# A cross-network kernel on one core: fused splits and products, sums by a DMA, a shorter ring

## The chip, the cores and the metric

The kernel runs on one core of one Trainium2 chip. The metric is the device time of one execution in microseconds (us). In this document TensorE is PE in the rows (its weight loads PEld), VectorE DVE, ScalarE ACT, GpSimd POOL and SyncE SP.

## What is computed

A compressed interaction network of three layers, for 512 examples, 39 fields and 16 values d per field. Each layer takes all products of a field of x with a row of h, and multiplies them with a weight matrix. The first half of a layer's result is the next layer's h, the second half (of the last layer all of it) goes to the output, summed over d.

```python
h = x                                    # x: (512, 39, 16)
for i, (W, b) in enumerate(zip(Ws, bs)):  # each W ends in L = 128
    z = jnp.einsum('bfd,bgd->bfgd', x, h)
    cur = relu(jnp.einsum('bfgd,fgl->bld', z, W.reshape(39, h.shape[1], L)) + b[None, :, None])
    if i != n - 1:
        h, direct = cur[:, :L // 2], cur[:, L // 2:]
    else:
        direct = cur
    outs.append(direct)
return jnp.concatenate(outs, axis=1).sum(-1)   # (512, 256)
```

## The kernel before

The 16 values of d are independent until the last sum, and the kernel goes through them one by one: a chunk is one d with all 512 examples as columns. The products of a layer are laid on 128 partitions in tiles of 512 columns: 7 tiles in layer 0 (which uses the symmetry of x with itself), 20 in layers 1 and 2. Two tiles make a **group** (GROUP, L34); layer 0 has 4 groups, layers 1 and 2 have 10 each.

An iteration has 24 groups, in the order of STEPS (L59): places 0 to 9 are layer 1 of chunk i (A_LAST is place 9), 10 to 13 the last four groups of layer 2 of chunk i-1 (B_LAST), 14 to 17 layer 0 of chunk i+1 (C_LAST), 18 to 23 the first six groups of layer 2 of chunk i. Iterations run from -1 to 16; iterations 1 to 12 are in a loop of two each, the others are written out. The groups of iteration -1 and those of layers 1 and 2 in iteration 0 use unsplit weights in fp32.

VectorE makes each group's products (`make`, L355, the instruction is L384): x from SBUF times h from PSUM. How a tile then goes through TensorE is written in MIX (L48) for each group as (split on VectorE, split on GpSimd, native):

- A **native** tile is multiplied in fp32 (weights wn), which TensorE runs as two matmuls in a row.
- A **split** tile is rounded to fp32r by ScalarE (zh, `round_products`, L472); the rest zl = z - zh is made by GpSimd (`split_products`, L593) or VectorE (`split`, L397, whose products lie in the PSUM buffer zv). TensorE then runs three fp32r matmuls: zh with wh and zh with wl (the high passes), zl with wh (the low pass).

In `group` (L640) TensorE's matmuls of a group are sorted by kind: WHOLE (native) first, then HIGH, then LOW, and each kind waits for what makes it: z_made, zh_ready, and vect_split or pool_split. A group's last matmul raises group_used. Before `make` writes z it waits until the group RING = 12 places back is used; `round_products` waits the same way with HIGHS = 8. Each engine takes its instructions in order.

ScalarE also reads the accumulators (`relu_out`, L474, `relu_last`, L489): behind group 17 (at its place 22) accumulator 0, which gives h1 for the next iteration's groups 0 to 9 and a half of direct01; at place 16 accumulator 1, which gives h2; at place 20 accumulator 2, which gives direct2. GpSimd adds direct01 to sum01 behind its split of group 1 (`add_first`, L607) and direct2 to sum2 at place 21 (`add_last`, L600). SyncE loads the x tiles of later chunks as soon as the products that used the old ones are made (L277 to L301).

## Time and profile before

| | us |
|---|---|
| median of 3 runs | 562.1 |
| lowest and highest | 561.92, 562.78 |
| the profiled execution's own time | 562.94 |
| its span in the profile | 561.1 |

The profile shows one execution. Its span begins with the first and ends with the last instruction; the 1.8 us between span and time lie around it. In the rows, "x4" is a run of four instructions that are shown as one, from the first one's start to the last one's end; neighbours of different width can be merged in it under the first one's form. "[0.57 <-ACT zh L472]" is idle time of that engine before the row, and what ended it. Matmul durations are modelled and overlap, so their starts are what can be used.

### The profile page before, as it was taken

The page shows a single profiled execution, that of the slowest core. Times are in us where ns is not written, and L with a number is a line of the kernel's source. Part 1 is how long each engine was busy: PE and PEld are TensorE (multiplying, and loading weights), DVE is VectorE, ACT ScalarE, POOL GpSimd, SP SyncE. Part 2 cuts the span into 40 slices and gives each one's busy share as a digit, 9 for nine tenths or more (in the row PEclk, how much of TensorE's full clock was granted, in tenths as well). Part 3 has the DMA queues.
Part 4 walks back from the last instruction along what each step waited for, and adds up shares of the span by engine and source line. Part 5 has one row for each costly group of instructions (what it writes and reads, how often), then busy time and mean ns, then how long its engine had stood idle before and what let it go on. Part 6 is the DMA issues. An engine that isn't in the chain of part 4 may idle for free.

```text
span 561.1 us, 7890 instructions
## 1 busy us (share of the span) xinstructions
PE 554.2 (99%) x2013; PEld 377.5 (67%) x2013; DVE 534.9 (95%) x484; ACT 389.7 (69%) x517; POOL 514.8 (92%) x336
## 2 busy tenths in 40 slices
PE   8989999999999999999999999999999999999997
PEld 3445676766767767677677677776676766767665
DVE  4679999999999999999999999999999999999985
ACT  2354686967769686786967769586786967768553
POOL 2287999999999999999999999999999999999995
PEclk9999999999999999999999999999999999999999
DMA  8994992936729185491927639194581927630001
GB/s 334 423 413 178 425 418 98 355 152 238 285 86 371 65 322 201 179 344 47 364 113 267 257 109 375 40 349 175 204 319 72 369 84 285 220 127 23 2 1 37
DMA packets 21103, 122.41 MB, mean 218 GB/s; under 512 B 2400, under 2 KB 3552, under 8 KB 8928
## 3 DMA queue, kind: packets, MB, share of 16 engines
q1 hardware_dynamic: 21088, 122.24, 57.3%
q8 instruction: 6, 0.10, 0.1%
q14 instruction: 9, 0.07, 0.0%
HBM read 121.70 MB, written 0.52 MB: 218 GB/s over the span
## 4 chain that ended last, share of the span: by engine, by line
PE 92%; DMA 5%; DVE 1%; issue 1%; ACT 0%; SPq 0%; DVEq 0%; ACTq 0%
PE acc L694 92%; DMA xr<-in_xr_rows 5%; DVE z L384 1%; ACT zh L472 0%; DVE zv L384 0%; DVE zh L394 0%; DVE sum L444 0%; PE acc L731 0%; SPq L315 0%; SPq L314 0%; SPq L313 0%; PE h_in L731 0%; SPq L273 0%; ACT xr L551 0%; DVEq L380 0%
## 5 line engine op out<-in xcount | busy, mean ns | idle before, releaser
L593 POOL TENSOR_TENSOR zl<-z,zh 128x512 fp32r<-128x512 f32 (+1 forms) x273 | 460.8, 1724 | 17.8 <-ACT zh L472 16.5
L384 DVE TENSOR_TENSOR z<-xb,h_in 128x1024 f32<-128x1024 f32 x259 | 304.8, 1214 | 11.4 <-issue 5.0
L472 ACT ACTIVATE zh<-z 128x512 fp32r<-128x512 f32 (+1 forms) x273 | 214.6, 796 | 105.1 <-DVE z L384 90.8
L694 PE MATMUL acc<-zh,wh 128*128 128x512 f32 x546 | 280.4, 518 | 1.5 <-DVE zh L394 1.5
L694 PE MATMUL acc<-zh,wl 128*128 128x512 f32 x500 | 196.5, 393 | 0.0
L694 PE MATMUL acc<-zl,wh 128*128 128x512 f32 x531 | 179.5, 394 | 0.0
L694 PE MATMUL acc<-z,wn 128*128 128x512 f32 x334 | 170.3, 591 | 0.0
L694 PEld LDWEIGHTS acc<-zh,wh 128*128 128x128 f32 x546 | 102.6, 188 | 58.8 <-issue 25.7
L694 PEld LDWEIGHTS acc<-zh,wl 128*128 128x128 f32 x500 | 94.0, 188 | 55.1 <-issue 40.6
L694 PEld LDWEIGHTS acc<-zl,wh 128*128 128x128 f32 x531 | 99.4, 188 | 24.0 <-POOL zl L593 0.6
L472 ACT ACTIVATE zh<-zv 128x1024 fp32r<-128x1024 f32 (+1 forms) x91 | 87.2, 958 | 35.2 <-DVE zv L384 32.9
L397 DVE TENSOR_TENSOR zl<-zv,zh 128x1024 fp32r<-128x1024 f32 x76 | 93.0, 1223 | 0.4
L384 DVE TENSOR_TENSOR zv<-xb,h_in 128x1024 f32<-128x1024 f32 x61 | 74.7, 1224 | 0.6
L694 PEld LDWEIGHTS acc<-z,wn 128*128 128x128 f32 x334 | 62.7, 188 | 14.2
L384 DVE TENSOR_TENSOR z<-xr,x3p 128x1024 f32<-128x1024 f32 (+1 forms) x34 | 40.6, 1198 | 3.9 <-DMA xr<-in_xr_rows 3.8
L482 ACT ACTIVATE h_in<-acc,bias 64x512 f32<-64x512 f32 x62 | 40.3, 650 | 4.2 <-PE acc L694 3.0
L694 PE MATMUL acc<-z,xb 128*128 128x512 f32 (+2 forms) x78 | 35.1, 600 | 0.6 <-DVE xb L420 0.3
L580 POOL TENSOR_TENSOR wl<-xb,wh 128x128 fp32r<-128x128 f32 (+1 forms) x23 | 12.5, 578 | 21.6 <-ACT wh L460 21.4
L384 DVE TENSOR_TENSOR zv<-xr,x3p 128x1024 f32<-128x1024 f32 (+1 forms) x30 | 28.7, 956 | 0.1
L694 PEld LDWEIGHTS acc<-z,xb 128*128 128x128 f32 (+2 forms) x78 | 14.2, 189 | 20.9 <-issue 19.7
L486 ACT ACTIVATE direct<-acc,bias 64x512 f32<-64x512 f32 x30 | 20.6, 685 | 0.8
L607 POOL TENSOR_TENSOR sum<-sum,direct 128x512 f32<-128x512 f32 x15 | 19.5, 1301 | 0.0
(36 smaller groups left out, 85.1 us busy)
## 6 DMA issues: line engine op xcount, KB each, us to landing
xb<-in_x_rows SPq DMA_DIRECT2D x80, 1024.0 KB, 5.2
xr<-in_xr_rows SPq DMA_DIRECT2D x15, 1024.0 KB, 5.2
xr<-in_xr_rows SPq DMA_DIRECT2D x16, 768.0 KB, 4.4
x<-in_x_rows SPq DMA_DIRECT2D x16, 256.0 KB, 3.6
xb<-in_w SPq DMA_DIRECT2D x2, 768.0 KB, 12.1
xr<-in_xr_rows SPq DMA_DIRECT2D x2, 512.0 KB, 5.2
xb<-in_w SPq DMA_DIRECT2D x2, 512.0 KB, 10.2
xb<-in_w0a SPq DMA_DIRECT2D x1, 448.0 KB, 5.0
```

The costliest lines, as they stand in the source:

```text
L384: dve.tensor_tensor(to, xs[0:rw, t0:t0 + n, :], h[layer][0:rw, :].unsqueeze(1).to_broadcast([rw, n, B]), ALU.mult).then_inc(z_made, 1)
L397: dve.tensor_tensor(zl[0:rw, slot, :, :], zv[0:rw, :, :], zh[0:rw, zh_at(i, s):zh_at(i, s) + 2, :].bitcast(F32), ALU.subtract).then_inc(ve ...
L472: act.activation(zh[0:rw, zh_at(i, s):zh_at(i, s) + k, :], src, ACT.Copy).then_inc(zh_ready, 1)
L482: act.activation(h[layer + 1][half * H:(half + 1) * H, :], acc[layer][0:H, :], ACT.Relu, bias=bias[0:H, layer:layer + 1]).then_inc(h_ready ...
L486: act.activation(direct, acc[layer][H:L, :], ACT.Relu, bias=bias[H:L, layer:layer + 1]).then_inc(acc_read[layer], 1)
L580: pool.tensor_tensor(wl[:, at:at + many, :], stage[:, s0:s0 + many, :], wh[:, at:at + many, :].bitcast(F32), ALU.subtract).then_inc(w_spli ...
L593: pool.tensor_tensor(zl[0:rw, slot, 0:p, :], z[0:rw, slot, 0:p, :], hi.bitcast(F32), ALU.subtract).then_inc(pool_split, 1)
L607: pool.tensor_tensor(sum01[:], sum01[:], direct01[:], ALU.add).then_inc(added01, 1)
L694: mm = pe.matmul(into[:], w, zz, start=first and m == 0, stop=last and m == len(parts) - 1)
```

## The change

Seven things change together.

1. In layer 2, groups 3 and 7 (places 21 and 11) go from one split and one native tile to two split tiles, both split on GpSimd.
2. From iteration 1 on, VectorE makes the products of places 1 and 2, 5 and 6, 18 and 19, 21 and 22 by one instruction each (128x2048). It waits for what both need: with the ring, for the group eight places back from the second.
3. GpSimd splits the groups of places 2 and 3, 6 and 7, 8 and 9, 12 and 13, 18 and 19 by one instruction each (three tiles, 128x1536), once the second is rounded.
4. RING is 8. The buffer zh has two tiles in each of its eight places, where every second place had one.
5. The two adds on GpSimd go. direct01 and direct2 lie in one tile, sum01 and sum2 in another, and GpSimd issues one DMA with accumulation an iteration, behind its split of group 1. ScalarE waits for its landing (summed) before it overwrites direct01 or direct2.
6. TensorE's order in a group is HIGH, WHOLE, LOW. The native tile has no wait of its own where a high pass goes before it.
7. GpSimd's iterations 1 and 2 are written out ahead of its loop.

```diff
-RING = 12
+RING = 8
-       2: [PP, PN, VV, PN, PP, PN, VV, PN, PN, PS]}
+       2: [PP, PN, VV, PP, PP, PN, VV, PP, PN, PS]}
-WHOLE, HIGH, LOW = range(3)
+TOGETHER = (1, 5, 18, 21)
+HIGH, WHOLE, LOW = range(3)
+SPLIT_TOGETHER = (2, 6, 8, 12, 18)
...
-            def make(i, s, par):
+            def make(i, s, par, many=1):
...
-                over = groups_over(i, s)
+                over = groups_over(i, s + many - 1)
...
-                    to = z[0:rw, slot, 0:n, :]
+                    to = z_rows[0:rw, GROUP * slot:GROUP * slot + n, :]
...
-                                  ALU.mult).then_inc(z_made, 1)
+                                  ALU.mult).then_inc(z_made, many)
...
-                    make(i, s, par)
+                    both = not (isinstance(i, int) and i < 1)
+                    if both and s in TOGETHER:
+                        make(i, s, par, 2)
+                    elif not (both and s - 1 in TOGETHER):
+                        make(i, s, par)
...
-                act.wait_ge(added2, i)
+                act.wait_ge(summed, 16 * i)
...
+                if s - 1 in SPLIT_TOGETHER:
+                    assert mix(i, s - 1) == PP and slot > 0
+                    p, slot, many = p + GROUP, slot - 1, 2
                 pool.wait_ge(zh_ready, rounded_over(i, s))
...
-                pool.tensor_tensor(sum2[:], sum2[:], direct2[:], ALU.add).then_inc(added2, 1)
...
-                pool.tensor_tensor(sum01[:], sum01[:], direct01[:], ALU.add).then_inc(added01, 1)
...
+                    if due:
+                        pool.dma_start(sums[:], direct[:], accum_op=ALU.add).then_inc(summed, 16)
...
-                        if kind == WHOLE:
+                        if kind == HIGH:
+                            pe.wait_ge(zh_ready, rounded_over(i, s))
+                        elif kind == WHOLE and m == 0:
                             pe.wait_ge(z_made, groups_over(i, s))
-                        elif kind == HIGH:
-                            pe.wait_ge(zh_ready, rounded_over(i, s))
+                        elif kind == WHOLE:
+                            pass
```

**GpSimd across the loop's turn**, places 21, 22, 23 and then 1, 2, 3 of the next iteration. Before:

```order
L593 TENSOR_TENSOR zl<-z,zh 128x512 [waits zh_ready]
L600 TENSOR_TENSOR sum2<-sum2,direct2 128x512 [waits added2,acc2_read]
...
L593 TENSOR_TENSOR zl<-z,zh 128x1024 [waits zh_ready]
...
L593 TENSOR_TENSOR zl<-z,zh 128x512 [waits zh_ready]
...
L593 TENSOR_TENSOR zl<-z,zh 128x512 [waits zh_ready]
...
L607 TENSOR_TENSOR sum01<-sum01,direct01 128x512 [waits added01,acc0_read]
...
L593 TENSOR_TENSOR zl<-z,zh 128x1024 [waits zh_ready]
...
L593 TENSOR_TENSOR zl<-z,zh 128x512 [waits zh_ready]
```

And in the changed kernel, from place 21 too:

```order
L606 TENSOR_TENSOR zl<-z,zh 128x1024 [waits zh_ready]
...
L606 TENSOR_TENSOR zl<-z,zh 128x1024 [waits zh_ready]
...
L606 TENSOR_TENSOR zl<-z,zh 128x512 [waits zh_ready]
...
L606 TENSOR_TENSOR zl<-z,zh 128x512 [waits zh_ready]
L624 DMA sums<-direct 128x1024
...
L606 TENSOR_TENSOR zl<-z,zh 128x1536 [waits zh_ready]
...
L606 TENSOR_TENSOR zl<-z,zh 128x512 [waits zh_ready]
```

The split of place 21 has two tiles, the two adds are gone, a DMA follows the split of place 1, and places 2 and 3 are one split of three tiles.

**VectorE at places 17 to 22**, in the first of the loop's two iterations; zv products are those that VectorE splits itself. Before:

```order
L384 TENSOR_TENSOR zv<-xr,x3p 128x512 [waits vect_split]
L380 REGISTER_ALU [waits h2_ready,x_in1_0]
L384 TENSOR_TENSOR z<-xb1,h_in2 128x1024 [waits group_used]
...
L384 TENSOR_TENSOR z<-xb1,h_in2 128x1024 [waits group_used]
L394 TENSOR_TENSOR zh<-zv,zh 32x512 [waits zh_ready]
...
L384 TENSOR_TENSOR zv<-xb1,h_in2 128x1024 [waits vect_split]
...
L384 TENSOR_TENSOR z<-xb1,h_in2 128x1024 [waits group_used]
L397 TENSOR_TENSOR zl<-zv,zh 128x1024 [waits zh_ready]
...
L384 TENSOR_TENSOR z<-xb1,h_in2 128x1024 [waits group_used]
```

And in the changed kernel:

```order
L392 TENSOR_TENSOR zv<-xr,x3p 128x512 [waits vect_split]
L388 REGISTER_ALU [waits h2_ready,x_in1_0]
L392 TENSOR_TENSOR z<-xb1,h_in2 128x2048 [waits group_used]
...
L402 TENSOR_TENSOR zh<-zv,zh 32x512 [waits zh_ready]
...
L392 TENSOR_TENSOR zv<-xb1,h_in2 128x1024 [waits vect_split]
...
L392 TENSOR_TENSOR z<-xb1,h_in2 128x2048 [waits group_used]
L405 TENSOR_TENSOR zl<-zv,zh 128x1024 [waits zh_ready]
```

The pair 18 and 19 stands ahead of the split of place 17 as both products did before, and the pair 21 and 22 now stands ahead of the split of place 20.

## Rows read from the trace of the kernel before

**Rows 1.** The page: busy us, share of the span, and instructions of each engine.

```profile
PE 554.2 (99%) x2013; PEld 377.5 (67%) x2013; DVE 534.9 (95%) x484; ACT 389.7 (69%) x517; POOL 514.8 (92%) x336
```

**Rows 2.** A stretch: PE, PEld, DVE, ACT, POOL busy us; clock, DMA share, GB/s.

```profile
195.00:228.00 33.00, 33.00 (x126) 23.29 (x124) 32.90 (x31) 24.78 (x32) 32.34 (x21) 1.00 0.60 222
```

**Rows 3.** Timeline of ScalarE: start us, duration us, engine, line, operation, tiles, [idle before].

```profile
206.47 0.60 ACT L500 ACTIVATE x3p<-x 128x512 f32<-128x512 f32 x1
...
236.19 1.33 ACT L482 ACTIVATE h_in<-acc,bias 64x512 f32<-64x512 f32 x2
...
239.97 0.60 ACT L500 ACTIVATE x3p<-x 128x512 f32<-128x512 f32 x1
```

**Rows 4.** Who waited for whom: us in total, times, longest us.

```profile
PEld acc L694 <- ACT zh L472: 16.9, 70, 0.2
...
PEld acc L694 <- POOL zl L593: 0.6, 2, 0.4
```

**Rows 5.** Timeline of ScalarE behind TensorE's group 17 of an iteration.

```profile
244.80 1.33 ACT L482 ACTIVATE h_in<-acc,bias 64x512 f32<-64x512 f32 x2 [0.22 <-PE acc L694]
...
246.86 1.58 ACT L472 ACTIVATE zh<-z 128x1024 fp32r<-128x1024 f32 x2
```

**Rows 6.** Groups of instructions by form; the columns are count, busy us, mean ns.

```profile
L384 DVE TENSOR_TENSOR z<-xb,h_in 128x1024 f32<-128x1024 f32 x259 | 304.8, 1214 | 11.4 <-issue 5.0 <-ACT h_in L530 4.1 <-DMA xb<-in_x_rows 1.7
...
L593 POOL TENSOR_TENSOR zl<-z,zh 128x1024 fp32r<-128x1024 f32 x106 | 254.0, 2402 | 14.2 <-ACT zh L472 12.9
L593 POOL TENSOR_TENSOR zl<-z,zh 128x512 fp32r<-128x512 f32 x167 | 212.8, 1294 | 3.6 <-ACT zh L472 3.6
...
L472 ACT ACTIVATE zh<-z 128x1024 fp32r<-128x1024 f32 x106 | 112.2, 1059 | 91.8 <-DVE z L384 87.9 <-PE acc L694 3.2
...
L384 DVE TENSOR_TENSOR zv<-xr,x3p 128x512 f32<-128x512 f32 x15 | 10.3, 689 | 0.0
```

**Rows 7.** Timeline of GpSimd, from an iteration's end into the next.

```profile
248.00 4.90 POOL L593 TENSOR_TENSOR zl<-z,zh 128x1024 fp32r<-128x1024 f32 x3
252.86 1.29 POOL L607 TENSOR_TENSOR sum<-sum,direct 128x512 f32<-128x512 f32 x1
254.12 7.25 POOL L593 TENSOR_TENSOR zl<-z,zh 128x1024 fp32r<-128x1024 f32 x4
```

**Rows 8.** Timeline of all engines, at TensorE's group 2.

```profile
257.05 0.42 PEld L694 LDWEIGHTS acc<-zl,wh 128*128 128x128 f32 x2
```

**Rows 9.** Timeline of TensorE's matmuls around an fp32 tile (z,wn, in two halves).

```profile
212.47 1.02 PE L694 MATMUL acc<-z,wn 128*128 128x512 f32 x2
...
213.56 0.40 PE L694 MATMUL acc<-zh,wl 128*128 128x512 f32 x1
213.79 0.40 PE L694 MATMUL acc<-zl,wh 128*128 128x512 f32 x1
```

**Rows 10.** Timeline of VectorE; later rows: group 17's split, group 20's product.

```profile
222.91 4.60 DVE L384 TENSOR_TENSOR z<-xb,h_in 128x1024 f32<-128x1024 f32 x4
...
240.71 0.68 DVE L394 TENSOR_TENSOR zh<-zv,zh 32x512 fp32r<-32x512 f32 x1
241.43 1.23 DVE L384 TENSOR_TENSOR zv<-xb,h_in 128x1024 f32<-128x1024 f32 x1
```

**Rows 11.** Timeline of TensorE: group 11's last matmul, and group 17's only one.

```profile
237.11 0.40 PE L694 MATMUL acc<-zl,wh 128*128 128x512 f32 x1
...
244.37 0.62 PE L694 MATMUL acc<-zh,wh 128*128 128x512 f32 x2
```

**Rows 12.** Timeline of SyncE: one load's issue in the steady part.

```profile
207.27 0.33 SPq L273 DMA_DIRECT2D x<-in_x_rows  x1
```

**Rows 13.** Timelines of VectorE, GpSimd and the weight loads in iteration 15.

```profile
537.63 2.35 DVE L384 TENSOR_TENSOR z<-xb,h_in 128x1024 f32<-128x1024 f32 x2 [2.17 <-issue]
...
540.08 4.90 POOL L593 TENSOR_TENSOR zl<-z,zh 128x1024 fp32r<-128x1024 f32 x3 [0.46 <-ACT zh L472]
...
542.54 0.30 PEld L694 LDWEIGHTS acc<-zl,wh 128*128 128x128 f32 x2 [0.39 <-POOL zl L593]
```

More of the change, by code:

```diff
@@ L120, in zh_at @@
     slot = (groups_over(i if isinstance(i, int) else STEADY, s) - 1) % HIGHS
-    return slot // 2 * 3 + slot % 2 * 2
+    return GROUP * slot
 SPLIT, NATIVE = {}, {}
@@ L214, in cin_kernel @@
         zl = sb("zl", [P, RING, GROUP, B], F32R)
[L215 removed]
+        zh = sb("zh", [P, HIGHS * GROUP, B], F32R)
         wh = sb("wh", [P, len(SPLIT), L], F32R)
@@ L218, in cin_kernel @@
         wn = sb("wn", [P, len(NATIVE), L], F32)
-        direct01 = sb("direct01", [P, B], F32)
-        direct2 = sb("direct2", [P, B], F32)
-        sum01 = sb("sum01", [P, B], F32)
-        sum2 = sb("sum2", [P, B], F32)
+        direct = sb("direct", [P, 2, B], F32)
+        sums = sb("sums", [P, 2, B], F32)
+        direct01, direct2, sum01, sum2 = direct[:, 0, :], direct[:, 1, :], sums[:, 0, :], sums[:, 1, :]
         bias = sb("bias", [P, 3], F32)
@@ L229, in cin_kernel @@
         zv = pb("zv", [P, 2, B])
+        z_rows = z[:].rearrange("p s k b -> p (s k) b")
+        zl_rows = zl[:].rearrange("p s k b -> p (s k) b")
         stage = xb[1][:].rearrange("p t (a l) -> p (t a) l", l=L)
@@ L359, in make @@
                 rw, n, slot = P, tiles_of(layer, g), slot_of(i, s)
-                over = groups_over(i, s)
+                over = groups_over(i, s + many - 1)
+                if many > 1:
+                    assert slot + many <= RING and n == GROUP == tiles_of(layer, g + 1) and STEPS[s + 1] == (layer, g + 1, off)
+                    assert mix(i, s)[0] == mix(i, s + 1)[0] == 0
+                    n = many * GROUP
                 if layer == 0 and isinstance(i, int) and i < 0 and g == 0:
@@ L364, in make @@
                 elif layer == 0:
-                    dve.wait_ge(xr_in[g // XLOAD], 16 * (i + 2))
+                    for q in range(g // XLOAD, (g + many - 1) // XLOAD + 1):
+                        dve.wait_ge(xr_in[q], 16 * (i + 2))
                     if g == 0:
@@ L370, in make @@
                     nth = (i + off) // 2 if isinstance(i, int) else (i + off - (par + off) % 2) // 2
-                    dve.wait_ge(x_in[(par + off) % 2][g // XLOAD], 16 * (nth + 1))
+                    for q in range(g // XLOAD, (g + many - 1) // XLOAD + 1):
+                        dve.wait_ge(x_in[(par + off) % 2][q], 16 * (nth + 1))
                     if g == 0:
@@ L404, in iteration @@
                 for s in steps_of(i):
-                    make(i, s, par)
+                    both = not (isinstance(i, int) and i < 1)
[3 more added lines that the diff above has]
+                        make(i, s, par)
                     if mix(i, s)[0]:
-                        split_after[s + (2 if s == C_LAST else 1)] = s
+                        split_after[s + (1 if s != C_LAST else 0 if isinstance(i, int) and i < 1 else 2)] = s
                     if s in split_after:
@@ L411, in iteration @@
                     split(i, s)
-            dve.memset(sum01[:], 0.0).then_inc(cleared, 1)
-            dve.memset(sum2[:], 0.0).then_inc(cleared, 1)
+            dve.memset(sums[:], 0.0).then_inc(cleared, 1)
             folded, first = stage_at(0, 0), STEP[0, 0]
@@ L476, in relu_out @@
                 act.wait_ge(group_used, group)
-                if layer == 1:
-                    act.wait_ge(added01, i + 1)
+                if layer == 1 and not (isinstance(i, int) and i < 1):
+                    act.wait_ge(summed, 16 * i)
                 if h_free is not None:
@@ L611, in iteration @@
                 for s in steps_of(i):
+                    due = s == 1 and not (number and i < 1)
+                    if due:
+                        pool.wait_ge(acc_read[0], i + 1)
+                        pool.wait_ge(acc_read[1], i)
+                        if number and i == 1:
+                            pool.wait_ge(added01, 1)
+                            pool.wait_ge(added2, 1)
+                        else:
+                            pool.wait_ge(acc_read[2], i - 1)
+                            pool.wait_ge(summed, 16 * (i - 1))
                     split_products(i, s)
-                    if s == 1 and not (number and i < 1):
-                        add_first(i - 1)
-                    if s == B_LAST + LAG[2] + 1 and not (number and (i < 1 or i == D - 1)):
-                        add_last(i)
+                    if due:
+                        pool.dma_start(sums[:], direct[:], accum_op=ALU.add).then_inc(summed, 16)
             pool.memset(direct2[:], 0.0).then_inc(blank_ready, 1)
@@ L629, in _ @@
             split_weights(2, W2_ORDER, SPLIT_GROUPS[0] + SPLIT_GROUPS[1])
-            with pool.Fori(0, (D - 4) // 2) as pair:
+            iteration(1)
+            iteration(2)
+            with pool.Fori(1, (D - 4) // 2) as pair:
                 iteration(2 * pair + 1)
@@ L722, in _ @@
             pe.wait_ge(ident_in, 16)
-            pe.wait_ge(added01, D + 1)
+            pe.wait_ge(added01, 2)
             for k in range(B // P):
@@ L727, in _ @@
             for n in range(2):
-                pe.wait_ge(added2, D + 1 + n)
+                pe.wait_ge(added2, 3 + n)
                 for k in range(half_rows):
```

29 lines of the change are left out of this document (10 added, 19 removed).

## The prediction

> **What bounds the kernel now.** Four engines are shown busy for 92 to 99% or so of the span, ScalarE for 69% [rows 1], so shares alone decide nothing. I read next the stretches of the steady part [rows 2]: VectorE is busy 32.90 us of 33.00, GpSimd 32.34, and the clock is granted in full (1.00, so the 2.4 GHz level), so no step below changes it. The length of an iteration comes from the same ScalarE copy one iteration apart, 206.47 and 239.97: 33.50 us [rows 3]. Then who waits: TensorE's weight loads wait for a GpSimd split twice in the whole run (0.6 us); their 70 waits for a rounding are at most 0.2 us, which I take for part of the turn from an fp32 tile to fp32r ones [rows 4]; ScalarE waits 0.22 us for TensorE before it makes h1 [rows 5]. So **TensorE sets the pace**, its matmuls follow each other without a hole, and, as I read it, VectorE is held to that pace at one place: the rounding of group 22 stands behind the reading of accumulator 0 in ScalarE's queue. In steady state I number the groups of an iteration 0 to 23 as STEPS does: 0 to 9 layer 1, 10 to 13 the tail of layer 2, 14 to 17 layer 0, 18 to 23 layer 2.
>
> The slack that matters is on the chain behind that reading. Group 17 ends at 244.77; ScalarE, which waited for it, starts at 244.80 on h1 and at 246.86 on the rounding of group 22, which takes 1.06 [rows 5, 6]. GpSimd starts the split of group 22 at 248.00, does 22, 23 and 1 in 4.90, adds sum01 at 252.86, and starts group 2 at 254.12 [rows 7]. With 2.40 for that split [rows 6] it ends at 256.52; TensorE loads the weights of group 2's low passes at 257.05 [rows 8]. **0.5 us are spare**, and the change works on both sides of them.
>
> **TensorE.** A split tile is three fp32r matmuls 0.23 us apart (213.56 to 213.79), so 0.69. From the first half of an fp32 tile's matmul (212.47) to the second matmul of the following tile (213.56) are 1.09; less one fp32r matmul, the fp32 tile costs 0.86 [rows 9]. A swap saves 0.17. Group 11 is swapped in 16 iterations and group 21 in 15: 31 x 0.17 = **5.3 us less**, 0.34 an iteration, and a TensorE floor of 33.50 - 0.34 = 33.16. High passes first: the fp32 tile still stands between fp32r ones, once per group, so the turn between types is neither added nor lost. At worst it costs 0.2 (the longest wait of [rows 4]) at each of 9 such groups once more, 1.8 an iteration, or it vanishes, 1.8 gained; I take 0 since the count of turns is the same. The group now starts on the rounding instead of the product; the cover is the 0.2 of [rows 4].
>
> **VectorE.** A product of 128x1024 takes 1.21 us alone, but four in a row take 4.60, 1.13 each [rows 6, 10]. From 0.69 for 512 columns and 1.21 for 1024, the fixed part is 0.16, so 2048 columns take 2.26 and a pair saves 0.08 against two in a row: 0.3 an iteration. The splits of groups 0, 4 and 20 stand one product further from their rounding, which can only help. Its floor falls to 33.2 or less: enough, not more.
>
> **GpSimd, amount.** 1.29 for one tile, 2.40 for two: 1.11 a tile and 0.18 fixed [rows 6]. Per iteration: two more tiles +2.2, five fused splits -5 x 0.14 (in a row the fixed part shows as 0.14) = -0.7, two adds -2.5, and the issue of one DMA, X. It is busy 32.34 of 33.00, so 32.8 of an iteration [rows 2]: 32.8 - 1.0 + X = 31.8 + X. For X under 1.3 the amount fits under 33.16.
>
> **GpSimd, order.** Here it does not fit. Between the rounding of group 22 and the low passes of group 2 stand now: 22, 23, 1, the DMA, and one split of three tiles for 2 and 3. Group 2's low parts come 1.11 later for the third tile, 1.26 earlier for the add (252.86 to 254.12), X later for the DMA; TensorE gets there 0.17 sooner. Spare: 0.5 - 1.11 + 1.26 - 0.17 - X = **0.5 - X**.
>
> X is in no row. The lower bound is SyncE's issue of a load, 0.33 [rows 12], which leaves descriptors to hardware; GpSimd's instruction that goes, an add over the same partitions, costs 1.26; the longest it does in an iteration is 2.40 [rows 6]. I take **X = 0.8**, half way between the issue and the add, since it is an issue on that slower engine. The Trainium skill, DMA: Bandwidth & Descriptors, section Latency and other measured facts, gives about 1 us to first byte for a GpSimd DMA because its cores emit the descriptors; by it the sum below would be 2.8 us more. No row here shows it.
>
> **ScalarE and the ring.** h1 needs accumulator 0 read at group 22's place, behind the rounding of 21. The products of 21 and 22 are now one instruction, and 21 has two tiles to round. How early can it be? The pair 18/19 may not start before group 11 is used (19 - 8), where a ring of twelve asked for group 7. A group ends 0.40 behind the start of its last matmul (244.37 and 244.77 for group 17), so group 11, whose last starts at 237.11, ends at 237.51 [rows 5, 11]. From there: the pair 0.03 + 2.26, the split of group 17 0.71, product 20 1.27, the pair 21/22 0.03 + 2.26 [rows 10] = 6.56; rounding 21 takes 1.09 more: 7.65. Group 17 ends 244.77 - 237.51 = 7.26 after group 11. So ScalarE turns to accumulator 0 **0.4 us later** than now. With this the wait on group 2's low passes is X + 0.4 - 0.5 = **0.7 us an iteration**, and an iteration lasts 33.16 + 0.7 = 33.9. It comes in iterations 2 to 15: 14 x 0.7 = 9.8.
>
> The DMA's own time hides: DMA engines are busy 60% [rows 2], and the next writer of direct, ScalarE at place 16, comes 16.8 us behind the place of the DMA (252.86 less one iteration, to 236.19) [rows 3, 7]. Its 0.5 MB stand beside 222 GB/s x 33.5 us = 7.4 MB [rows 2]. The loads that SyncE issues behind products wait up to one product longer, for data used most of an iteration later.
>
> **The end.** In iteration 15 the chain from h2 is bare: products from 537.63, split of group 18 from 540.08, and TensorE already waits 0.39 for it [rows 13]. Now both products come together at 539.9, both roundings are needed (1.06 + 0.53), and the split takes 3.51: 539.9 + 1.65 + 3.51 = 545.1 against 540.08 + 2.40 = 542.5, 2.6 more; the swap of group 11 just ahead is lost in it, 0.2. In iteration 16 groups 12 and 13 are split at once behind a two-tile group 11: about 0.6 more. **3.4 us.** Start: two of GpSimd's splits of weights are 128 columns wider, a quarter of a tile's 1.11 each, 0.6 together; iteration 0's TensorE work on fp32 weights (no split needed) hides it, and 0.6 is what it costs if not.
>
> **Sum.** -5.3 + 9.8 + 3.4 = **+7.9 us**. The profiled execution took 562.94 (span 561.1, 1.8 around it), 0.8 above the median of 562.1. So 570.8 for such a run, and 570.0 as a median.
>
> **Rivals.** (1) *The issue is nearly free and the spare time holds:* X + 0.4 at most 0.5, or ScalarE not late and X under 0.5. Then no wait: -5.3 + 3.4 = -1.9, 560.2; with half of the end's cost, 559. For it: SyncE's 0.33; decides from X = 0.2 (or 0.6 if ScalarE isn't late), where 14 waits of 0.13 eat the 1.9. Against: even the plainest instruction of GpSimd pays a fixed part of 0.14 to 0.18, and this one describes 128 rows on both sides. The Trainium skill, same page, section Anatomy of one DMA, lists descriptor generation as small and the dispatch as about 50 ns; by it X is near 0.05 and this rival is the result. No row here bears it out. (2) *It lands between*: waits of 0.05 to 0.2 give back what TensorE gains, 561 to 563. (3) *The issue costs more than the add:* up to X = 2.4, a wait of 2.3: 32.2 - 1.9 = +30, 592. The amount of GpSimd (31.8 + 2.4 = 34.2) is not yet the limit then, its order is. (4) *The change is not what it says:* VectorE's pairs save nothing, its floor stays near 33.5; then 0.3 x 14 = 4 us of the gain go, hidden under the wait of my forecast.
>
> **Chances.** Forecast (waits of 0.3 to 1.2 an iteration, 564 to 577) 0.60, rival 1 0.22, rival 2 0.10, rival 3 0.08; rival 4 changes none of them. The range, 559 to 577, takes in rival 1 and X up to the add's 1.26 (a wait of 1.16: 16.2 - 1.9 = +14.3, 576.4). Faster by over 0.2% 0.22, within 0.2% (about what a measurement of this kernel tells from no change) 0.10, slower 0.68.
>
> **What would show it.** In the changed trace: TensorE's weight loads wait for GpSimd at group 2, some 14 times, 0.7 us each; the iteration is 33.9 long; h1's reading starts 0.4 us later behind group 17 than the 0.03 now; VectorE waits for group_used before the pair 18/19; the DMA row on GpSimd shows X as the gap between the split of group 1 and the three-tile one. I am wrong if that gap is under 0.3 us, if the three-tile split is not near 3.5 us, if the waits sit at other groups (12 and 18 have less than 1 us spare too), or if the end shows no wait at group 18.

## The result, and the profile after

| | before | after |
|---|---|---|
| median of the runs | 562.0 us (561.6 to 562.8) | 573.2 us (572.6 to 573.5) |
| span of the profiled execution | 561.1 us | 571.5 us |
| after / before | | 1.0187, 95% interval 1.0173 to 1.0200 |

The change costs 11.2 us. The page of the changed kernel, busy time and share of each engine (before: [rows 1]):

```profile
PE 553.8 (97%) x2044; PEld 382.4 (67%) x2044; DVE 531.3 (93%) x423; ACT 397.7 (70%) x517; POOL 516.0 (90%) x246
```

The shares of TensorE, VectorE and GpSimd are lower than before, because the span is longer, and ScalarE's is 70% instead of 69%: nothing became a new limit by its amount, something waits. Who waited for whom (before: [rows 4]):

```profile
PEld acc L706 <- POOL zl L606: 28.1, 52, 3.2
...
PE acc L706 <- POOL zl L606: 11.7, 18, 2.8
...
DVE z L392 <- PE acc L706: 8.2, 14, 4.2
```

TensorE's weight loads waited 0.6 us for GpSimd's splits before, and 28.1 now. Not all of that is lost, as each such wait holds a gap that is there anyway. By the lengths of TensorE's groups 10.8 us are lost at group 2 in iterations 2 to 15, 3.1 in iteration 1, and 4.7 at groups 18 and 19 of iteration 15. The third row is mostly the ring of eight: before the pair 18/19 VectorE waits some 0.3 us for a used group in each iteration; the longest, 4.2, is in iteration 15 and is the wait for h2. Where TensorE's wait sits, its timeline of weight loads at group 2 of iteration 7 tells (this is the place of [rows 8]; TensorE waits there in each of the iterations 2 to 15, 0.72 to 0.96 us):

```profile
259.80 0.19 PEld L706 LDWEIGHTS acc<-zh,wl 128*128 128x128 f32 x1
260.90 0.30 PEld L706 LDWEIGHTS acc<-zl,wh 128*128 128x128 f32 x2 [0.91 <-POOL zl L606]
```

Some 0.2 of these 0.91 are the usual gap; from end to end of its last matmul the group takes 2.14 where the same group takes 1.39 elsewhere, so the wait is 0.75 here. What stands ahead of it on GpSimd, from its timeline (before: [rows 7]):

```profile
251.59 4.91 POOL L606 TENSOR_TENSOR zl<-z,zh 128x1024 fp32r<-128x1024 f32 x3 [0.62 <-ACT zh L482]
256.44 0.87 POOL L624 DMA_DIRECT2D sums<-direct  x1
257.05 19.01 POOL L606 TENSOR_TENSOR zl<-z,zh 128x1536 fp32r<-128x1536 f32 x7
```

Splits of groups 22, 23 and 1, the issue of the adding DMA, then the joined split of groups 2 and 3, first of seven without a gap. And ahead of that, TensorE's group 17 and ScalarE's reading of accumulator 0 (before: [rows 11] and [rows 5]):

```profile
247.57 0.62 PE L706 MATMUL acc<-zh,wh 128*128 128x512 f32 x2
```

```profile
247.44 1.06 ACT L482 ACTIVATE zh<-z 128x1024 fp32r<-128x1024 f32 x1 [1.23 <-DVE z L392]
248.41 1.31 ACT L492 ACTIVATE h_in<-acc,bias 64x512 f32<-64x512 f32 x2
```

The first of the two matmuls of 247.57 is group 17's and ends at 247.97. ScalarE sits idle 1.23 for a product, rounds group 21, and turns to the accumulator at 248.41: 0.44 behind the group, where it was 0.04.

The steady iteration, from the same ScalarE copy one iteration apart (before: [rows 3]):

```profile
208.26 0.60 ACT L510 ACTIVATE x3p<-x 128x512 f32<-128x512 f32 x1
...
242.05 0.60 ACT L510 ACTIVATE x3p<-x 128x512 f32<-128x512 f32 x1
```

That is 33.79 us, where it was 33.50. Less the wait of 0.75 it is 33.04, what TensorE would need.

The end, as windows of two us in iteration 15 (columns as in [rows 2]), and TensorE's timeline at group 18:

```profile
550.00:552.00 2.00, 0.28 (x1) 0.28 (x2) 2.00 (x3) 1.82 (x2) 2.00 (x2) 0.96 0.00 0
552.00:554.00 2.00, 2.00 (x5) 1.46 (x5) 2.00 (x2) 1.41 (x2) 2.00 (x2) 0.50 0.01 4
554.00:556.00 2.00, 2.00 (x6) 0.98 (x5) 1.97 (x3) 1.30 (x2) 2.00 (x2) 0.68 0.00 0
```

```profile
551.73 1.13 PE L706 MATMUL acc<-zl,wh 128*128 128x512 f32 x2 [2.80 <-POOL zl L606]
```

TensorE idles 2.80 us, and then works on with a granted clock of 0.50, that is at 1.2 GHz: five matmuls in two us, where the window from 556 to 558 has ten. By its length group 18 loses 3.5, and group 19 another 1.2 by the clock. How much of the 3.5 is the clock, the twelfth run shows: there TensorE idles the same 2.80 with the clock at 1.00, and group 18 loses 3.1. So the clock costs 0.4 and 1.2, 1.6 together.

Where the 10.4 us between the two profiled spans lie, by the ends of TensorE's groups in both traces, beside the same parts of the forecast's sum:

| | forecast | measured |
|---|---|---|
| to the end of group 0 of iteration 2 | -0.3 | +1.4 |
| the 13 iterations from there | +4.7 | +4.2 |
| the rest of iteration 15, and 16 | +3.6 | +4.8 |

The +1.4 of the start has three parts. 0.5 lie ahead of iteration 0, where executions differ anyway: group 17 of iteration -1 ends between 15.0 and 16.7 us in the traces of the changed kernel and its variants, which are alike up to there. In iteration 0 the changed kernel is 1.7 faster, because of an eighth part of the change, which the list above leaves out: in iteration 0 VectorE splits group 17 at once instead of two places later. Iteration 1 is 2.6 longer, by four waits of 0.4, 1.5, 0.4 and 0.8 at groups 2, 8, 12 and 18. The longest, at group 8:

```profile
65.45 0.30 PEld L706 LDWEIGHTS acc<-zl,wh 128*128 128x128 f32 x2 [1.61 <-POOL zl L606]
```

Followed back, this wait doesn't begin on GpSimd. The joined split of places 8 and 9 starts behind 1.02 us of idle time, as the roundings come late, and they wait for VectorE, which stands still for a load of x tiles (L268), the first one that SyncE issues behind the adding DMA:

```profile
61.92 3.48 POOL L606 TENSOR_TENSOR zl<-z,zh 128x1536 fp32r<-128x1536 f32 x1 [1.02 <-ACT zh L482]
```

```profile
58.76 2.35 DVE L392 TENSOR_TENSOR z<-xb,h_in 128x1024 f32<-128x1024 f32 x2 [2.17 <-DMA xb<-in_x_rows]
```

```profile
50.79 1.02 POOL L624 DMA_DIRECT2D sums<-direct  x1
```

```profile
51.47 0.33 SPq L268 DMA_DIRECT2D xb<-in_x_rows  x1
```

That load, by its size and its us from issue to landing, in the changed kernel, in the kernel before and in the first run below, where the adding DMA comes 4.8 us later:

```profile
xb<-in_x_rows SPq DMA_DIRECT2D x1, 1024.0 KB, 7.2
```

```profile
xb<-in_x_rows SPq DMA_DIRECT2D x1, 1024.0 KB, 4.8
```

```profile
xb<-in_x_rows SPq DMA_DIRECT2D x1, 1024.0 KB, 4.9
```

### The profile page after: what moved, and what is told of

Its sections match the earlier page's. It is cut to its first block, busy times and chain, and to the rows that moved or that the text cites. A ratio compares the mean times of both kernels' runs of the same rounds, so it can differ in the third digit from the quotient of the medians.

```text
span 571.5 us, 7741 instructions
## 1 busy us (share of the span) xinstructions
PE 553.8 (97%) x2044; PEld 382.4 (67%) x2044; DVE 531.3 (93%) x423; ACT 397.7 (70%) x517; POOL 516.0 (90%) x246
## 4 chain that ended last, share of the span: by engine, by line
PE 59%; POOL 14%; DVE 9%; issue 9%; ACT 5%; DMA 2%; DVEq 0%; SPq 0%; ACTq 0%; POOLq 0%
PE acc L706 59%; POOL zl L606 12%; DVE z L392 8%; ACT h_in L492 3%; POOL sums L624 2%; ACT zh L482 2%; DMA xb<-in_x_rows 1%; DMA xr<-in_xr_rows 1%; DVE zv L392 1%; PE acc L716 0%; DVEq L388 0%; ACTq L480 0%; DVEq L384 0%; DVE zh L402 0%; DVEq L399 0%
## 5 line engine op out<-in xcount | busy, mean ns | idle before, releaser
L606 POOL TENSOR_TENSOR zl<-z,zh 128x1536 fp32r<-128x1536 f32 (+2 forms) x197 | 488.3, 2563 | 24.9 <-ACT zh L482 24.8
L392 DVE TENSOR_TENSOR z<-xb,h_in 128x1024 f32<-128x1024 f32 (+1 forms) x199 | 301.1, 1536 | 17.2 <-PE acc L706 8.2
L482 ACT ACTIVATE zh<-z 128x1024 fp32r<-128x1024 f32 (+1 forms) x273 | 224.8, 844 | 108.2 <-DVE z L392 98.4
L706 PE MATMUL acc<-zl,wh 128*128 128x512 f32 x562 | 243.8, 495 | 11.8 <-POOL zl L606 11.7
L706 PE MATMUL acc<-zh,wh 128*128 128x512 f32 x577 | 224.9, 394 | 0.0
L706 PE MATMUL acc<-zh,wl 128*128 128x512 f32 x531 | 208.6, 393 | 0.0
L706 PEld LDWEIGHTS acc<-zl,wh 128*128 128x128 f32 x562 | 103.8, 188 | 69.4 <-POOL zl L606 28.1
L706 PE MATMUL acc<-z,wn 128*128 128x512 f32 x272 | 139.6, 594 | 0.0
L706 PEld LDWEIGHTS acc<-z,wn 128*128 128x128 f32 x272 | 51.4, 189 | 11.5
L590 POOL TENSOR_TENSOR wl<-xb,wh 128x256 fp32r<-128x256 f32 (+1 forms) x23 | 13.0, 600 | 21.4 <-ACT wh L470 21.3
L624 POOL DMA_DIRECT2D sums<-direct x15 | 13.1, 873 | 0.0
```

Source lines behind the costliest of these rows:

```text
L392: dve.tensor_tensor(to, xs[0:rw, t0:t0 + n, :], h[layer][0:rw, :].unsqueeze(1).to_broadcast([rw, n, B]), ALU.mult).then_inc(z_made, many)
L482: act.activation(zh[0:rw, zh_at(i, s):zh_at(i, s) + k, :], src, ACT.Copy).then_inc(zh_ready, 1)
L590: pool.tensor_tensor(wl[:, at:at + many, :], stage[:, s0:s0 + many, :], wh[:, at:at + many, :].bitcast(F32), ALU.subtract).then_inc(w_spli ...
L606: pool.tensor_tensor(zl_rows[:, GROUP * slot:GROUP * slot + p, :], z_rows[:, GROUP * slot:GROUP * slot + p, :], zh[:, at:at + p, :].bitcas ...
L624: pool.dma_start(sums[:], direct[:], accum_op=ALU.add).then_inc(summed, 16)
L706: mm = pe.matmul(into[:], w, zz, start=first and m == 0, stop=last and m == len(parts) - 1)
```

## The experiments

Lengths of an iteration below are taken over four iterations in the middle of a run, from the copy shown above. The lengths of waits are a group's length from end to end, less its length where it doesn't wait. "The first run" is experiment 1, and so on. All diffs are against the changed kernel, but for the tenth. The changed kernel's own numbers for comparison: 573.2 us, iteration 33.79, waits of 0.75 at group 2.

**1. The DMA one split later.**

```diff
-                    if due:
+                    if s == 3 and not (number and i < 1):
                         pool.dma_start(sums[:], direct[:], accum_op=ALU.add).then_inc(summed, 16)
```

> The changed kernel with one thing moved: the adding DMA is issued after the split of groups 2 and 3 instead of ahead of it. Theory (GpSimd's chain into group 2): its issue cost 0.89 us (257.05 to the end of the next split, less the split itself) ahead of the low passes that TensorE waits for, and the wait there is 0.74, so the wait goes and the steady iteration falls from 33.79 to 33.1 to 33.2; over 14 iterations -9 us, time about 564. Rival (the wait is VectorE's, products that come late by the pairs of products, and GpSimd would be late without the DMA too): the iteration stays at 33.7 to 33.8, time about 572.

565.9 us (ratio to before 1.0068, 1.0054 to 1.0082), iteration 33.52: nearer the theory's 564 than the rival's 572. The wait at group 2 is gone, so the DMA's issue is a real term of that chain. But 33.52 is not 33.1: TensorE now waits at group 12, 0.40 in each iteration, where the changed kernel shows none, and 0.1 at group 8. Weight loads of iteration 7 in this kernel:

```profile
271.84 0.30 PEld L706 LDWEIGHTS acc<-zl,wh 128*128 128x128 f32 x2 [0.55 <-POOL zl L606]
```

The wait at group 2 had hidden this one: while TensorE stood 0.75 there, GpSimd caught up for the joined split of 12 and 13.

This run also shows what the adding DMA did in iteration 1. Issued at 55.56 instead of 50.79, it comes when the load of x tiles is nearly done: the load lands in 4.9 us, VectorE doesn't wait for it, the wait at group 8 falls from 1.46 to 0.65, the one at group 18 is gone, and iteration 1 lasts 34.4 instead of 36.1. It is so in every trace: in the changed kernel and the six runs where the adding DMA is issued 0.4 to 1.8 us ahead of the load, the load takes 6.0 to 7.3 us and VectorE idles 0.7 to 2.6; in the other seven kernels, where it comes later or not at all, the load takes 4.8 to 5.0 and VectorE doesn't idle there.

**2. Groups 2 and 3 split apart.**

```diff
-SPLIT_TOGETHER = (2, 6, 8, 12, 18)
+SPLIT_TOGETHER = (6, 8, 12, 18)
```

> The changed kernel with group 2 split alone again (and group 3 alone), the other four joined splits kept. Theory: the third tile costs 1.11 us ahead of the low passes of group 2, more than the wait of 0.74, so the wait goes: iteration 33.1 to 33.2, time about 564. Group 3's own low passes are then the next to be looked at: their split starts after the issue and group 2's split and ends 0.2 later than now, against 1.4 us that TensorE spends on group 2. Rival (VectorE's pairs): iteration 33.7 to 33.8, time about 572.

569.6 us (1.0146, 1.0123 to 1.0170; single runs from 568.4 to 572.0), iteration 33.64: between the theory's 564 and the rival's 572. Again the wait at group 2 is gone and one of 0.4 stands at group 12. So the third tile is as good a cause as the DMA, and again the gain stops at the next place. Part of why it comes out worse than the first: the split that is not joined costs GpSimd 0.1 to 0.2 more in its unbroken row, and group 8 waits too, 0.2 in most iterations (0.1 in the first run).

**3. No pair of products 21/22.**

```diff
-TOGETHER = (1, 5, 18, 21)
+TOGETHER = (1, 5, 18)
```

> The changed kernel without the pair of products of groups 21 and 22; the other three pairs stay. Theory: the relu of h1 on ScalarE comes 0.40 us sooner, and so does all that GpSimd does behind it, so the wait at group 2 falls from 0.74 to 0.34: iteration 33.39, 14 x 0.40 = 5.6 less, time about 567.7. Rival (VectorE's pairs set it): the whole wait goes, iteration 33.1 to 33.2, time about 564. Rival (the 0.40 is no part of the chain): no change, 573.

567.5 us (1.0097, 1.0082 to 1.0113), iteration 33.42, waits of 0.36 at group 2 (0.34 expected). The theory holds, and neither rival does. ScalarE's timeline behind group 17, which ends at 245.81 here:

```profile
244.16 1.06 ACT L482 ACTIVATE zh<-z 128x1024 fp32r<-128x1024 f32 x1 [0.16 <-DVE z L392]
245.84 1.33 ACT L492 ACTIVATE h_in<-acc,bias 64x512 f32<-64x512 f32 x2 [0.62 <-PE acc L706]
```

The rounding of group 21 is done in time, ScalarE waits 0.62 for TensorE and starts 0.04 behind it, as before the change.

**4. The first three at once, with the DMA behind group 9.**

```diff
-TOGETHER = (1, 5, 18, 21)
+TOGETHER = (1, 5, 18)
...
-SPLIT_TOGETHER = (2, 6, 8, 12, 18)
+SPLIT_TOGETHER = (6, 8, 12, 18)
...
-                    if due:
+                    if s == 9 and not (number and i < 1):
```

> The changed kernel with all three: the DMA issued after group 9's split, group 2 split alone, no pair 21/22. Theory: the three costs add up to 2.4 us ahead of a wait of 0.74, so taking all away gives no more than taking the DMA or the third tile alone: TensorE's own 33.1 to 33.2, time about 564. Rival (more than one place waits, and the first one cured uncovers the next): clearly under the first two kernels, 560 or less.

659.0 us (1.172, 1.1705 to 1.1737), far from both expectations. It tells nothing of the three causes, and something else: how late the DMA may be. Its place is the cause, by GpSimd's and ScalarE's timelines of one steady iteration:

```profile
225.20 0.83 POOL L624 DMA_DIRECT2D sums<-direct  x1
```

```profile
235.03 1.33 ACT L492 ACTIVATE h_in<-acc,bias 64x512 f32<-64x512 f32 x2 [6.66 <-DMA sums<-direct]
```

ScalarE may not write direct again before the DMA has landed, so it stands 6.66 us ahead of h2, and VectorE and GpSimd behind it. The prediction's cover of 16.8 us was real at the DMA's place, and is used up eight places on. The landing itself takes 9.9 us here (median), 4.5 in the changed kernel; why it doubled stays open.

**5. The two swapped tiles put back.**

```diff
-       2: [PP, PN, VV, PP, PP, PN, VV, PP, PN, PS]}
+       2: [PP, PN, VV, PN, PP, PN, VV, PN, PN, PS]}
```

> The changed kernel with the two swapped tiles (groups 3 and 7 of layer 2, places 21 and 11) put back to one split and one native tile. Theory (chain): from group 17 through h1's relu, GpSimd and the low passes of group 2 TensorE is not the bound, so the tile at place 21 (1.56 to 1.37) costs nothing, it only eats the wait at group 2 (0.74 to 0.55), and the tile at place 11 costs its 0.20: iteration 33.99, and with iterations 0 and 16 some 2.5 to 3 us more, about 576. Rival (TensorE's work adds, whatever waits there are): iteration 34.17, 31 tiles x 0.19 = 5.9 more, about 579. Rival (GpSimd's work sets the iteration, and two tiles less give it 2.2 us): faster than 573.

569.8 us (1.0130, 1.0116 to 1.0144), iteration 33.60: the changed kernel is faster without its swap. The theory and the first rival miss; the second rival has the direction (faster than 573), but not for its reason. The theory took 0.19 off the wait of 0.75; in truth the wait falls by 0.6, to 0.14. The other 0.4 is the rounding of group 21: with one tile it takes 0.63 instead of 1.06, and ScalarE starts on accumulator 0 only 0.04 behind group 17, which ends at 247.22 here:

```profile
246.69 0.63 ACT L482 ACTIVATE zh<-z 128x512 fp32r<-128x512 f32 x1 [1.23 <-DVE z L392]
247.26 1.33 ACT L492 ACTIVATE h_in<-acc,bias 64x512 f32<-64x512 f32 x2
```

So in the changed kernel the delay of 0.40 needs both the pair and the two-tile rounding, and taking away either one removes all of it (third run and this one). The pair 18/19 also waits 0.3 for the ring of eight ahead of them; what part of the delay that is, no run shows. The rival of GpSimd's amount would have needed 2.2 less of an iteration, and it is 0.19. TensorE's own time is 33.60 - 0.14 = 33.46 without the swap, 33.04 with it: 0.42, or 0.21 for each tile.

**6. The last two iterations without pairs and joined splits.**

```diff
-                    both = not (isinstance(i, int) and i < 1)
+                    both = not (isinstance(i, int) and (i < 1 or i >= D - 1))
...
-                if p == 0 or s in SPLIT_TOGETHER:
+                last = isinstance(i, int) and i >= D - 1
+                if p == 0 or (s in SPLIT_TOGETHER and not last):
                     return
-                if s - 1 in SPLIT_TOGETHER:
+                if s - 1 in SPLIT_TOGETHER and not last:
```

> The changed kernel with no pairs and no joined splits in iterations 15 and 16 (its last two), the rest unchanged. Theory: the wait at group 18 of iteration 15 (3.5 us) falls to about 0.5, and TensorE doesn't idle long enough there for its clock to fall (0.50 for the two us from 552), which gives back the 1.2 of group 19 too; the wait of 0.97 at group 2 of iteration 15 falls to 0.2. Sum -5, time about 568. Rival (the last iterations wait for layer 1's relu, which no joining touches): no more than the 1 us at group 2, time 572.

569.4 us (1.0129, 1.0116 to 1.0142): 3.9 less, of 5 expected. The wait at group 18 falls from 3.5 to 0.7, group 19 has its full clock. TensorE at group 18 in iteration 15 of this kernel:

```profile
549.65 0.73 PE L707 MATMUL acc<-zl,wh 128*128 128x512 f32 x2 [0.40 <-POOL zl L607]
```

What was not reckoned with: the groups 12 of iterations 15 and 16 wait 0.54 each, and group 22 of iteration 15 waits 0.33, now that less is lost ahead of them.

**7. First and third together.**

```diff
-TOGETHER = (1, 5, 18, 21)
+TOGETHER = (1, 5, 18)
...
-                    if due:
+                    if s == 3 and not (number and i < 1):
```

> Both of the first and third kernel: the DMA issued after the split of groups 2 and 3, and no pair of products of groups 21 and 22. Theory: in the first kernel TensorE waited 0.40 at group 12 instead, where GpSimd arrives at the end of an unbroken row of splits that began behind h1's relu; without the pair that row begins 0.40 sooner. So neither place waits: iteration 33.04 to 33.13 (33.79 less its waits of 0.74; 33.53 less 0.40), 14 x 0.45 = 6.3 under the first kernel's 565.9: about 559.6, under the kernel before. Rival (GpSimd's row is as long as the iteration, so the wait stays at group 12 wherever it begins): 33.5, time about 565.5.

563.9 us (1.0031, 1.0018 to 1.0043), iteration 33.33 to 33.38. Between theory and rival: the wait at group 12 falls from 0.40 to about 0.3, not to nothing. One reason is that the pair cost less by then: the rounding of group 22 ends 3.54 behind group 17 in the changed kernel, 3.32 in the first, 3.15 here, so only 0.17 was left to gain of the 0.40 that the theory took. As I read it, the loop from group 17 over the relu and GpSimd's row to group 12 and back to 17 is now the iteration.

**8. The same, and the end as in 6.**

```diff
-TOGETHER = (1, 5, 18, 21)
+TOGETHER = (1, 5, 18)
...
-                    both = not (isinstance(i, int) and i < 1)
+                    both = not (isinstance(i, int) and (i < 1 or i >= D - 1))
...
-                if s - 1 in SPLIT_TOGETHER:
+                if s - 1 in SPLIT_TOGETHER and not last:
...
-                    if due:
+                    if s == 3 and not (number and i < 1):
```

> The kernel before this one, and iterations 15 and 16 without pairs and joined splits. Theory: the end gives back another 4 to 4.4 (2.8 at group 18, 1.4 at group 19 of iteration 15 as the first kernel has them), time about 555.5, 1.2% under the kernel before. Rival (the end waits for the relu): 559.

561.9 us (0.9989, 0.9976 to 1.0002), no different from before, and over both expectations. The end gave back 2.1 of the 4 expected. In the seventh run the clock had not fallen behind the wait at group 18 (2.85 by the group's length), so its 1.4 was not there to gain.

**9. No joining at all.**

```diff
-TOGETHER = (1, 5, 18, 21)
+TOGETHER = ()
...
-SPLIT_TOGETHER = (2, 6, 8, 12, 18)
+SPLIT_TOGETHER = ()
```

> The changed kernel without any joining: no pairs of products, no joined splits, the adding DMA still ahead of group 2's split. Theory (loop group 17, h1's relu, GpSimd's row of splits, low passes, group 17): against the kernel before, which has 0.5 to spare at group 2 and 1.55 at group 12 (2.34 less the 0.79 from the last low operand to the group's end): the relu 0.43 later by group 21's two-tile rounding, the add gone for the issue (-1.29 + 0.87), TensorE 0.26 sooner at group 2: spare 0.25, no wait. At group 12 another 1.11 for group 11's second tile and 0.45 of TensorE: spare about 0. Iteration 33.04 to 33.15, and no longer wait at the end: time 556 to 558. Rival (the joins are not what costs; the DMA and the relu do): above 565.

565.7 us (1.0060, 1.0046 to 1.0074), iteration 33.57. So the nine joins together cost the changed kernel 7.5 us. The time is the rival's (above 565), but not its reason, since the joins do cost. The theory's 33.1 misses by half a microsecond, and one window of an iteration says why (columns as in [rows 2]):

```profile
188.00:221.60 33.60, 33.46 (x130) 23.92 (x129) 33.45 (x32) 25.71 (x32) 33.44 (x20) 1.00 0.65 234
```

VectorE is busy for 33.45 and GpSimd for 33.44 of 33.60. TensorE's waits (0.4 at group 12, small ones at 22) are where it shows, but they are no order of work any more: there is no room left. VectorE is so full that it makes the product of group 21 late by itself, and ScalarE turns to accumulator 0 0.74 behind group 17, which ends at 245.09 here, without any pair:

```profile
244.86 1.06 ACT L482 ACTIVATE zh<-z 128x1024 fp32r<-128x1024 f32 x1 [0.22 <-PE acc L706]
245.83 1.31 ACT L492 ACTIVATE h_in<-acc,bias 64x512 f32<-64x512 f32 x2
```

Both kinds of joins are what lets the iteration go below 33.5: without pairs VectorE is busy for 33.45 us, without joined splits GpSimd for 33.44, where the changed kernel has 33.20 and 32.75 in a window of 33.80.

**10. The kernel before, with the ring of eight and the swap alone.**

```diff
-RING = 12
+RING = 8
...
-       2: [PP, PN, VV, PN, PP, PN, VV, PN, PN, PS]}
+       2: [PP, PN, VV, PP, PP, PN, VV, PP, PN, PS]}
...
-    return slot // 2 * 3 + slot % 2 * 2
+    return GROUP * slot
...
-        assert _v + _p <= 2 - STEP[_layer, _t // GROUP] % 2
...
-        zh = sb("zh", [P, HIGHS // 2 * 3, B], F32R)
+        zh = sb("zh", [P, HIGHS * GROUP, B], F32R)
```

> The kernel before with the ring of eight, the layout of the high parts that this needs, and the two swapped tiles, nothing else. Theory (the same loop): the relu 0.43 later, GpSimd one tile (1.11) more ahead of group 12, TensorE 0.38 sooner, so the 1.55 to spare at group 12 turns into a wait of 0.37, which is what the swap saves: iteration 33.5, time 562, no change. Rival (TensorE's work is the bound before, so its saving shows): iteration 33.11, time 557.

583.8 us (1.0375, 1.0360 to 1.0389), iteration 34.98. Both expectations miss, and badly. One window of 35 us:

```profile
193.00:228.00 35.00, 33.86 (x130) 23.86 (x129) 33.52 (x31) 25.72 (x32) 35.00 (x22) 1.00 0.57 210
```

GpSimd is busy for all 35.00. I had followed the chain from the relu to group 12 and never added up GpSimd. The kernel before, over one iteration:

```profile
188.00:221.50 33.50, 33.50 (x127) 23.67 (x127) 33.40 (x31) 24.96 (x33) 32.84 (x21) 1.00 0.59 219
```

32.84 and two tiles at 1.11 make 35.06, more than 33.5, whatever the order. TensorE waits at groups 22, 2 and 12 in turn (1.3, 0.25 and 0.45), and no single place is the cause. The ring of eight isn't either: in this window VectorE waits for ScalarE twice (1.4 us) and never for a used group. The two adds are 2.5 us of GpSimd's work, so with them gone the swap fits.

**11. The eighth run, with groups 12 and 13 split apart.**

```diff
-TOGETHER = (1, 5, 18, 21)
+TOGETHER = (1, 5, 18)
...
-SPLIT_TOGETHER = (2, 6, 8, 12, 18)
+SPLIT_TOGETHER = (2, 6, 8, 18)
...
-                    both = not (isinstance(i, int) and i < 1)
+                    both = not (isinstance(i, int) and (i < 1 or i >= D - 1))
...
-                if s - 1 in SPLIT_TOGETHER:
+                if s - 1 in SPLIT_TOGETHER and not last:
...
-                    if due:
+                    if s == 3 and not (number and i < 1):
```

> The kernel of the eighth run (DMA after group 3's split, no pair 21/22, the last two iterations unjoined) with groups 12 and 13 split apart. Theory: it waits 0.25 to 0.3 at group 12 in every iteration, because the joined split holds group 12's low part back by a third tile (1.11): the wait goes, iteration 33.05 to 33.1, time 561.85 - 15 x 0.28 = 557.7. Rival (GpSimd's row as a whole is the bound, and the next of its joined splits takes the wait): 561 to 562.

558.9 us (0.9934, 0.9921 to 0.9948), iteration 33.17: **faster than the kernel before by 0.66%**, and than the changed one by 14.4 us. The theory's 557.7 is 1.2 too low, and the rival's wait at the next place is small: the wait at group 12 is gone, what is left is 0.1 at group 18. Its window of one iteration:

```profile
187.20:220.30 33.10, 33.10 (x129) 23.90 (x128) 33.00 (x28) 25.57 (x32) 32.83 (x16) 1.00 0.67 238
```

Three engines are now within 0.3 us of the iteration, so this order has little left to give.

**12. Group 17's split of iteration 0 late again.**

```diff
-                        split_after[s + (1 if s != C_LAST else 0 if isinstance(i, int) and i < 1 else 2)] = s
+                        split_after[s + (1 if s != C_LAST else 2)] = s
```

> The changed kernel with VectorE's split of group 17 in iteration 0 issued two places later again, as before and as in every other iteration. In the changed kernel group 17 of iteration 0 takes 0.23 instead of 1.99, so TensorE enters iteration 1 1.22 sooner than before; but there it then waits 3.1 us (0.45, 1.46, 0.40 and 0.79 at groups 2, 8, 12 and 18), since GpSimd comes late from the weights. Theory: the 1.76 is given back in those waits, so undoing it costs nothing: 573.2, iteration 1 in 34.3 to 34.9 instead of 36.1. Rival (it is a gain of its own, and the waits of iteration 1 are measured from TensorE's arrival): 1.76 more, 575.

574.8 us (1.0232, 1.0204 to 1.0260; single runs from 573.2 to 579.3). By the ends of TensorE's groups, group 0 of iteration 1 comes 0.8 later than in the changed kernel and group 0 of iteration 2 0.9 later, though group 0 of iteration 0 came 0.5 sooner in this run; iteration 1 still lasts 36.2, as the 36.1 there. The waits of iteration 1 did not shrink, so the early split is a gain of its own, as the rival has it, of 1.3 us by these ends (1.25 of them in group 17 itself, 1.48 instead of 0.23), and not of 1.76. The whole time can't confirm its size: the runs scatter more than the effect. What the expectation says of iteration 1, that GpSimd comes late from the weights, the traces don't bear out: GpSimd is done with them at 46.25 in the changed kernel (45.79 before) and then stands idle for ScalarE's rounding. This is the changed kernel's first split of iteration 1:

```profile
49.57 1.28 POOL L606 TENSOR_TENSOR zl<-z,zh 128x512 fp32r<-128x512 f32 x1 [3.32 <-ACT zh L482]
```

Group 8's load of x tiles is issued only behind TensorE's last group of iteration 0. So in this run it too is issued 0.8 later, takes 7.3 us, and group 8 loses 1.8.

## Why the prediction came out as it did

The sign, the mechanism of the steady iteration and the time (570.0 forecast, 573.2 measured) hold. The start does not, nor does the end: they come out 2.9 us over their parts of the sum together, and the iterations between 0.5 under theirs. By its steps:

- **Spare time at group 2 and its four terms: right.** A wait of 0.7 was forecast, 0.75 is there in the middle of the run, 0.72 to 0.96 over iterations 2 to 15. The adding DMA's issue X, for which no row of before had a price, was taken at 0.8, half way between two bounds, and that it came so near is in part luck: its row lasts 0.87, and from the low parts of group 1 to those of groups 2 and 3 pass 4.35 us, 0.89 more than a joined split. Read as the forecast says, as the gap between the two splits, it is only 0.6 (the splits of group 1 and of groups 2 and 3 overlap the issue's row at both ends). The reading of accumulator 0 comes 0.40 later, as forecast, and the three-tile split takes 3.5.
- **Which half of the ScalarE delay does what: incomplete.** The working named both the pair and the two-tile rounding, added them up in a chain, and did not see that either alone would have left the delay at nothing. The runs without one of them (3 and 5) show it.
- **TensorE's saving: right in kind, small.** 0.17 a tile was forecast, and 0.21 measured; the floor is 33.04 and not 33.16. The wait is 0.05 longer than forecast, so the two errors partly cancel: 33.86 forecast, 33.79 measured.
- **VectorE's pairs: right.** With three of them the iteration falls to 33.17 (run 11), and without any VectorE is full at 33.5 (run 9); rival 4 is out.
- **GpSimd's amount: right, but not used.** The sum 31.8 + X = 32.6 agrees with 32.75 measured. That the same sum shows why the adds must leave was not said, and run 10 was mis-forecast for it.
- **The start: the step that failed.** It was put at 0 beside two tiles of TensorE saved, -0.3 together, and this part is +1.4. The cost that it weighed, GpSimd's wider splits of the weights, is hidden as it says: they end 0.46 later, and GpSimd then idles 3.32 us. What it left out is the early split of group 17 in iteration 0 (1.3 to 1.8 us less), and four waits in iteration 1, 3.1 us together. 1.6 of these, at groups 8 and 18, go back to a cost that was put at nothing: "The DMA's own time hides". It hides in the steady iterations, but in iteration 1 the adding DMA runs beside a load of x tiles, which takes 7.2 us instead of 4.8, and VectorE idles 2.17 for it; with the DMA issued later (run 1) iteration 1 is 1.7 shorter. Why the waits that are left then, 1.4 us, are there stays open: TensorE comes there 1.2 us sooner than before, and GpSimd's first split of the iteration starts 0.2 later.
- **The end: its waits right, the clock left out.** 2.8 was forecast for the joined split of 18 and 19 and the tile just ahead, and where the clock stays up (run 12) group 18 loses 2.9 more than before. The 0.6 at groups 12 and 13 of iteration 16 is there too, 0.66 in run 12. In the changed kernel the clock fell behind the idle stretch: 1.6 more at groups 18 and 19, and group 12 of iteration 16 then doesn't wait, as TensorE comes to it later.
- **What the Trainium skill gives for the issue.** The Trainium skill, DMA: Bandwidth & Descriptors, section Anatomy of one DMA, lists descriptor generation as small and the dispatch as about 50 ns, which was rival 1. Here the issue's row on GpSimd lasts 0.87 us and the next low parts come 0.89 later, so this adding DMA over 128 partitions does not go by it. The Trainium skill, same page, section Latency and other measured facts, gives about 1 us to the first byte; that is near what the row shows, though it is not the same thing.

Of the change's parts, TensorE's order within a group, the ring of eight by itself and GpSimd's iterations written out were not undone in any run, so what each of them costs or saves is not shown.

The forecast said nothing of what would follow a cure. It listed less than 1 us spare at groups 12 and 18, and that is what the experiments ran into one after the other: 12 in runs 1, 2 and 7, then 18 in run 11.

## What to carry to other kernels

Before moving work between engines, add up each engine's busy time over one iteration, not over the span: with three engines at 98 to 100% of an iteration, what is moved must be paid for in full, and run 10 would have been seen from two rows. Then follow the loop of waits, and work out the spare time at every place that it feeds: taking one wait away gives only as much as the next place has spare. Joining instructions saves a fixed part on the engine and holds back the first half of the result; join where the consumer has more to spare than one tile, and not at the end, where nothing is queued ahead. And a new DMA has two costs beside its landing: its issue on the engine, and what it does to the loads in flight beside it; look for the one load that is used as soon as it lands.

## What was not expected of the hardware

- A GpSimd instruction that only issues an adding DMA of 512 KB lasts 0.87 us on that engine (15 of them, 0.83 to 1.0 in the fourth run), where SyncE's issue of a load takes 0.33 [rows 12]. It lands after 4.5 us, and after 9.9 in the fourth run.
- Issued 0.7 us ahead of a load of 1 MB, the adding DMA made that load land in 7.2 us instead of 4.8, and itself took 9.2 instead of 4.5; 4.8 us later it left the load at 4.9 (first run).
- TensorE's clock after an idle stretch at group 18 of iteration 15: it was granted 0.50 for some 3 us behind 2.80 us of idle time in the changed kernel, and behind 2.48, 2.51 and 2.70 in the first three runs. Behind 2.62 (fifth run) and 2.56 (seventh) it stayed at 1.00, and so it did behind the same 2.80 in the last run:

```profile
552.00:554.00 2.00, 1.46 (x6) 1.05 (x7) 2.00 (x3) 1.26 (x2) 2.00 (x2) 1.00 0.01 4
```

So a wait of this length cost another 1.4 to 1.6 us at groups 18 to 20 in four traces and nothing in three, and which it is could not be told from its length.
